# Rounding gate and up weights inside the top-four routing, and loading the sparse experts by an earlier signal in another slot order

## Chip, cores and metric

One core of a Trainium2 chip runs the whole program in one launch. The metric is the device time of one execution in microseconds (us); smaller is better. Of the kernel before there are three timed runs and one profiled execution.

## The reference

3327 tokens of 256 channels pass through four blocks, each added to its input: graph attention, attention with low-rank projections followed by a feed-forward block of experts, a graph convolution, and a second block of experts. The change touches the two blocks of experts.

The first one takes four of 16 experts for each token, and one shared expert for all:

```python
scores = jax.nn.sigmoid(x2 @ w_gate)
tw, ti = jax.lax.top_k(scores, TOP_K)
tw = tw / jnp.sum(tw, axis=-1, keepdims=True)
combine = jnp.sum(jax.nn.one_hot(ti, N_EXPERTS, dtype=x2.dtype) * tw[..., None], axis=1)
g = jnp.einsum('th,ehi->tei', x2, r_wg)
u = jnp.einsum('th,ehi->tei', x2, r_wu)
y = jnp.einsum('tei,eih->teh', jax.nn.silu(g) * u, r_wd)
routed = jnp.einsum('teh,te->th', y, combine)
```

The second one sends each token to two of 32 experts, with a bounded number of slots for each expert (`C = ceil(1.25 * 2 * tokens / 32)`, here 260):

```python
buf = jnp.zeros((N * C, D), x.dtype).at[dest].set(x_flat[token], mode='drop').reshape(N, C, D)
h = jax.nn.relu(jnp.einsum('ncd,ndh->nch', buf, W1) + b1[:, None, :])
o = (jnp.einsum('nch,nhd->ncd', h, W2) + b2[:, None, :]).reshape(N * C, D)
gathered = o[jnp.minimum(dest, N * C - 1)]
```

## The kernel before

The program is a row of stages. Each stage opens a block in which every engine runs its own list of instructions, ordered against the other engines by semaphores; at a block's end all engines meet, so the next block's first instruction waits for the last one of the block before. Tokens lie in T = 26 tiles of P = 128. A product of fp32 values is made of three fast ones: each operand is cut into a high part (ScalarE rounds it to fp32r with a Copy) and a remainder (VectorE subtracts the high part), and TensorE adds high x high, remainder x high and high x remainder.

**First block of experts.** `program` runs five blocks one after the other (lines 2495 to 2504). `normalise` leaves the tokens turned in `XT`. `route_four` (line 1517) multiplies them with the gate's weights on TensorE (line 1562, one accumulation for all 26 tiles), takes one `Exp` on ScalarE (line 1574), and finds the top four in one chain of VectorE (lines 1603 to 1615). Then TensorE turns the weights back (line 1568), ScalarE copies them to `rf_combT` (line 1578, 13 copies), and SyncE stores the whole in DRAM with one DMA (line 1550) and waits for it. `cut_tokens` (line 1619) cuts `XT` into `Xhi` and `Xlo` in 16 pieces. `cut_experts` (line 1640) loads the three weights of 17 experts (128 KB each) through a ring of four raw buffers and cuts them: SyncE issues three loads for one expert (lines 1659 and 1661) once VectorE has finished the expert four before, ScalarE rounds (line 1668), VectorE subtracts (line 1677). Only then `experts_dense` starts its products (line 1736).

**Second block of experts.** `conv_route` makes the convolution, chooses experts, and scatters the tokens' rows to slots of `slots_in` in DRAM. `experts_sparse` (line 2198) walks over 32 experts with 264 slots each, which lie as 3 groups of TOK = 88. Raw buffers make a ring of RAW = 4. In each step n:
- SyncE loads for one expert the slots `es_x`, `es_w1`, `es_w2` and the row `es_b2` spread over 88 partitions (lines 2257 to 2260). Load n waits until the bias of expert n - 4 is added (line 2255: `sp.wait_ge(biased, n + 1)`, a count that starts at 4).
- ScalarE rounds W2 of n and W1 of n + 1 (lines 2323, 2314; the latter waits for the whole load of n + 1), applies ReLU (2330), rounds the tokens of n + 1 (2318) and the hidden values (2335).
- VectorE makes the remainders (2362, 2345, 2349, 2367) and then adds the bias of n - 1 to its output (2356).
- TensorE does the first product of n (2284), turns the tokens of n + 1 (2275) and does the second product of n - 1 (2294).
- GpSimd's queue stores the output rows (2382).

In VectorE's list the bias of n - 1 stands behind the remainder of the hidden values of n:

```python
dve.wait_ge(hi_h, n + 1)
dve.tensor_tensor(hlo[s][:, :, :], h[s][:, :, :], hhi[s][:, :, :].bitcast(F32), ALU.subtract).then_inc(lo_h, 1)
if not first:
    bias(n - 1, (r - 1) % RAW)
```

`combine_two` (line 2389) gathers the rows of `slots_out` at the end.

## Time and profile before

| | us |
|---|---|
| three timed runs, median (lowest to highest) | 4120.57 (4117.59 to 4121.83) |
| the profiled execution | 4112.19 |
| its span, first to last instruction | 4110.8 |
| busy in the span: TensorE matmul | 3709.7 (90%) |
| VectorE | 2600.4 (63%) |
| ScalarE | 1702.0 (41%) |
| GpSimd | 1185.0 (29%) |

All starts are microseconds from the span's start. PE is TensorE's matmul, PEld its weight load, DVE is VectorE, ACT ScalarE, POOL GpSimd, SP SyncE; SPq and PEq are their sequencers. L1677 is line 1677 of the kernel. The end of a matmul is modelled, so matmuls that are pipelined overlap in the rows. PEclk is the granted clock of TensorE as a share of 2.4 GHz: 1.00 is that level and 0.50 is 1.2 GHz. The DMA share is the mean over 16 DMA engines. Buffer numbers are left out of names, so that `es_b` is both biases and `es_w` both weights.

### The profile page before, as it was taken

Reading aid. Unit: us, or ns where it says so; the run is one execution under the profiler, and the core shown is the slowest. Engines: PE = TensorE matmul, PEld = TensorE weight load, DVE = VectorE, ACT = ScalarE, POOL = GpSimd, SP = SyncE. Lnnn points to the kernel's source line nnn. Section 1 sums busy time; section 2 is a strip of 40 time slices with the busy share of each in tenths; the row PEclk is TensorE's granted clock in tenths of the full one; section 3 lists DMA queues with packets and bytes.
Section 4 is the critical chain, followed back from the end, with each engine's and each line's share of the span. In section 5 each row is a group of like instructions: output and inputs, shape, how many; then the busy total and the mean of one; then the engine's idle time right before and its main releaser. Section 6 shows DMA issues by size and latency. Waiting matters only on the chain. (4 is left out here: it accounts for less than half of the span.)

```text
span 4110.8 us, 67285 instructions
## 1 busy us (share of the span) xinstructions
PE 3709.7 (90%) x20044; PEld 2770.3 (67%) x20044; DVE 2600.4 (63%) x4677; ACT 1702.0 (41%) x2747; POOL 1185.0 (29%) x1044
## 2 busy tenths in 40 slices
PE   5999886899999999999999999999399999899580
PEld 4888752366666666666666666665299998799570
DVE  5888665867677676776767767644444444466464
ACT  3777542034334443433444443444333333344350
POOL 0000000033333433333433333444023332333115
PEclk9999898599999999999999999999599999899795
DMA  3333249110100101001010010000221211654473
GB/s 110 118 118 121 88 156 290 40 42 6 43 6 4 44 6 44 6 4 44 6 44 5 6 43 6 5 1 0 62 70 64 69 64 39 226 193 160 145 214 110
DMA packets 168629, 289.75 MB, mean 70 GB/s; under 512 B 47747, under 2 KB 144373, under 8 KB 159490
## 3 DMA queue, kind: packets, MB, share of 16 engines
q1 hardware_dynamic: 156348, 253.58, 19.9%
q0 software_dynamic: 12112, 34.08, 2.5%
q8 instruction: 87, 1.43, 0.1%
q14 instruction: 82, 0.67, 0.0%
HBM read 214.88 MB, written 72.97 MB: 70 GB/s over the span
## 5 line engine op out<-in xcount | busy, mean ns | idle before, releaser
L1350 ACT ACTIVATE at_P<-at_S 128x512 f32<-128x512 f32 x1352 | 808.9, 598 | 920.0 <-PE at_S L1397 805.3
L1223 DVE TENSOR_REDUCE at_part<-at_T 128x512 f32 (+1 forms) x1092 | 745.5, 690 | 407.5 <-PE at_T L1374 406.0
L1208 POOL TENSOR_TENSOR at_even<-at_even,at_P 128x512 f32<-128x512 f32 x568 | 735.2, 1294 | 806.1 <-ACT at_P L1350 799.7
L1412 PE MATMUL at_UR<-at_P,at_V 128*64 128x512 f32 x2496 | 598.9, 596 | 0.0
L1397 PE MATMUL at_S<-at_Qhi,at_Khi 98*128 (+1 forms) x1248 | 523.8, 420 | 1.4 <-ACT at_P L1350 1.4
L1397 PE MATMUL at_S<-at_Qlo,at_Khi 98*128 (+1 forms) x1248 | 488.9, 392 | 0.0
L1397 PE MATMUL at_S<-at_Qhi,at_Klo 98*128 (+1 forms) x1248 | 488.1, 391 | 0.0
L1374 PE MATMUL at_T<-at_Khi,at_Qhi 98*128 (+1 forms) x1092 | 425.3, 400 | 0.0
L1412 PEld LDWEIGHTS at_UR<-at_P,at_V 128*64 128x64 f32 x2496 | 182.6, 137 | 357.4 <-issue 331.8
L1236 DVE TENSOR_TENSOR at_odd<-at_odd,at_P 128x512 f32<-128x512 f32 x560 | 403.9, 721 | 26.4 <-ACT at_P L1350 6.3
L1397 PEld LDWEIGHTS at_S<-at_Qhi,at_Khi 98*128 98x128 f32 x1248 | 234.5, 188 | 124.8 <-issue 87.1
L620 PE MATMUL ga_acc<-Hf,ga_W 128*128 128x256 f32 x1352 | 310.6, 381 | 3.9
L1205 POOL TENSOR_TENSOR at_even<-at_P 128x512 f32<-128x512 f32 x56 | 72.1, 1288 | 760.0 <-ACT at_P L1350 392.7
L1789 POOL TENSOR_TENSOR ed_heavy<-ed_silu,ed_rows 128x256 f32<-128x256 f32 x208 | 153.6, 738 | 422.2 <-ACT ed_silu L1774 324.2
L620 PEld LDWEIGHTS ga_acc<-Hf,ga_W 128*128 128x128 f32 x1352 | 248.8, 190 | 38.9 <-issue 9.3
L1397 PEld LDWEIGHTS at_S<-at_Qlo,at_Khi 98*128 98x128 f32 x1248 | 234.2, 188 | 51.9
L1397 PEld LDWEIGHTS at_S<-at_Qhi,at_Klo 98*128 98x128 f32 x1248 | 235.0, 188 | 40.6
L1374 PEld LDWEIGHTS at_T<-at_Khi,at_Qhi 98*128 98x128 f32 x1092 | 204.7, 187 | 74.2 <-DVE at_part L1223 32.3
L1777 ACT ACTIVATE ed_ahi<-ed_a 128x256 fp32r<-128x256 f32 x221 | 92.3, 417 | 294.1 <-DVE ed_a L1822 294.1
L2023 PE MATMUL cr_acc<-Yhi,cr_hi 128*128 128x256 f32 x676 | 195.5, 289 | 15.2 <-DVE cr_lo L2109 15.2
L2023 PE MATMUL cr_acc<-Ylo,cr_hi 128*128 128x256 f32 x676 | 192.5, 285 | 0.0
L2023 PE MATMUL cr_acc<-Yhi,cr_lo 128*128 128x256 f32 x676 | 192.5, 285 | 0.0
(310 smaller groups left out, 6999.6 us busy)
## 6 DMA issues: line engine op xcount, KB each, us to landing
ga_adj<-in_adj_dram SPq DMA_DIRECT2D x26, 1664.0 KB, 6.8
cr_adj<-in_adjT_dram SPq DMA_DIRECT2D x26, 1664.0 KB, 7.3
ed_rows<-combine SPq DMA_DIRECT2D x52, 512.0 KB, 3.7
es_w<-in_L_ffn_W_dram SPq DMA_DIRECT2D x64, 256.0 KB
qc<-lu_hilo SPq DMA_DIRECT2D x32, 416.0 KB, 4.6
kc<-lu_hilo SPq DMA_DIRECT2D x32, 416.0 KB, 4.5
slots_in<-cr_zero POOLq DMA_DIRECT2D x11, 768.0 KB
es_x<-slots_in SPq DMA_DIRECT2D x32, 264.0 KB
```

Source lines behind the costliest of these rows:

```text
L620: done = pe.matmul(acc[s][:, :], W[g % 2][:, n, :], Hf[:, j, :], start=(j == 0), stop=(j == T - 1))
L1205: pool.tensor_tensor(even[:, :], Pr[slot_p(kind, 0)][:, :], Pr[slot_p(kind, 2)][:, :], ALU.add).then_inc(even_sum, 2)
L1208: pool.tensor_tensor(even[:, :], even[:, :], Pr[slot_p(kind, j)][:, :], ALU.add).then_inc(even_sum, 1)
L1223: dve.tensor_reduce(part[:, at, n:n + 1].rearrange("p a t -> p (a t)"), Tp[slot][:, :], AX.X, ALU.max).then_inc(top_part, 1)
L1236: dve.tensor_tensor(odd[:, :], odd[:, :], Pr[slot_p(kind, j)][:, :], ALU.add).then_inc(odd_sum, 1)
L1350: act.activation(Pr[slot_p(kind, j)][:, :], Sp[slot_s(kind, j)][:, :], ACT.Exp, scale=SCALE).then_inc(expd, 1)
L1374: done = pe.matmul(Tp[slot][:, :], Qhi[b][:, n * P:(n + 1) * P], Khi[b][:, bass.ds(kc * WIDE, WIDE)], start=True, stop=True)
L1397: done = pe.matmul(to[:, :], x[:, j * P:(j + 1) * P], y[:, from_q(c)], start=(n == 0), stop=(n == 2))
L1412: done = pe.matmul(Up[half * UP:(half + 1) * UP, :], V[b][:, j, :], Pr[slot_p(kind, j)][:, :], start=(j < 2), stop=(j >= T - 2))
L1777: act.activation(ahi[slot(e)][:, :], a[slot(e)][:, :], ACT.Copy).then_inc(hi_done, 1)
L1789: pool.tensor_tensor(heavy[slot(e)][:, :], silu[slot(e)][:, :], rows[n % 2][:, e % GROUP, :], ALU.mult).then_inc(weighed, 1)
L2023: done = pe.matmul(acc[s], a[s][:, j, :], y[:, j, :], start=(j == 0 and a is hi and y is Yhi), stop=(j == T - 1 and y is Ylo))
```

## The change

In the first block of experts, `route_four` takes over two of the cuts. Its SyncE list loads gate and up weights (not the down weights) of 17 experts behind the gate's own weights; ScalarE rounds them ahead of the `Exp`, VectorE subtracts ahead of its chain. ScalarE rounds the tokens behind the `Exp`, in 8 pieces, and VectorE subtracts behind its chain. The weights for the combination are stored in 13 pieces of 16 KB from a ring of four buffers instead of one DMA. `cut_tokens` and `cut_experts` are gone; a new block `cut_down` loads and cuts the down weights in seven parts.

In the second one, W1 and W2 of the first two experts are loaded by `conv_route` behind its last adjacency tile. Load n waits for the remainder of the hidden values of expert n - 4 (`lo_h`) instead of that expert's bias. The row b2 is no longer loaded with each expert: ScalarE's queue loads b1 and, in four parts, b2 of all experts at the start, and VectorE waits for a part before it needs it. The 264 slots of an expert are laid out with three consecutive slots to a partition (`(p q)`) instead of three groups of 88 (`(q p)`), in the loads and in the stores alike.

```diff
-def route_four(core, A, XT, combine):
+def route_four(core, A, XT, Xhi, Xlo, W, combine):
...
+    RAW = 4
+    x_high = core.sem("rf_x_high")
+    x_low = core.sem("rf_x_low")
+    raw_loaded = [core.sem(f"rf_raw_loaded{s}") for s in range(RAW)]
+    w_high = core.sem("rf_w_high")
+    w_low = core.sem("rf_w_low")
+    stored = [core.sem(f"rf_stored{s}") for s in range(4)]
...
-        combT = st.sb("rf_combT", [EXPERTS, NP])
+        combT = [st.sb(f"rf_combT{s}", [EXPERTS, 2 * P]) for s in range(4)]
...
-            sp.wait_ge(kept, T // 2 + 2)
-            sp.dma_start(combine, combT[:, :]).then_inc(stored, 16)
-            sp.wait_ge(stored, 16)
+            for e in range(ALL):
+                if e >= RAW:
+                    sp.wait_ge(w_low, 2 * (e - RAW + 1))
+                for n, name in enumerate(("wg", "wu")):
+                    source = A["L0_ffn_r_" + name][e] if e < EXPERTS else A["L0_ffn_sh_" + name]
+                    sp.dma_start(raw[e % RAW][:, n, :].rearrange("p (k i) -> p k i", k=KD),
+                                 source.rearrange("(k p) i -> p k i", p=P)).then_inc(raw_loaded[e % RAW], 16)
+            for i in range(T // 2):
+                sp.wait_ge(kept, i + 3)
+                sp.dma_start(combine[:, 2 * i * P:2 * (i + 1) * P], combT[i % 4][:, :]).then_inc(stored[i % 4], 16)
+            for s in range(4):
+                sp.wait_ge(stored[s], 16 * len(range(s, T // 2, 4)))
...
+            for x in range(ALL):
+                act.wait_ge(raw_loaded[x % RAW], 32 * (x // RAW + 1))
+                for n, name in enumerate(("wg", "wu")):
+                    act.activation(W[name][0][:, x, :], raw[x % RAW][:, n, :], ACT.Copy).then_inc(w_high, 1)
             act.wait_ge(prod, 1)
             act.activation(e[:, :, :], logits[:, :, :], ACT.Exp, scale=-1.0).then_inc(expd, 1)
+            for c in range(NCH):
+                cols = slice(c * CH, (c + 1) * CH)
+                act.activation(Xhi[:, :, cols], XT[:, :, cols], ACT.Copy).then_inc(x_high, 1)
             act.sem_inc(kept, 2)
             for i in range(T // 2):
                 act.wait_ge(turned, i + 1)
-                act.activation(combT[:, 2 * i * P:2 * (i + 1) * P].rearrange("e (s p) -> e s p", p=P),
+                if i >= 4:
+                    act.wait_ge(stored[i % 4], 16 * (i // 4))
+                act.activation(combT[i % 4][:, :].rearrange("e (s p) -> e s p", p=P),
                                turn[i % 2][0:EXPERTS, :, :], ACT.Copy).then_inc(kept, 1)
...
+            for x in range(ALL):
+                for n, name in enumerate(("wg", "wu")):
+                    dve.wait_ge(w_high, 2 * x + n + 1)
+                    dve.tensor_tensor(W[name][1][:, x, :], raw[x % RAW][:, n, :], W[name][0][:, x, :].bitcast(F32), ALU.subtract).then_inc(w_low, 1)
...
-def cut_tokens(core, tag, XT, Xhi, Xlo):
...
+            for c in range(NCH):
+                cols = slice(c * CH, (c + 1) * CH)
+                dve.wait_ge(x_high, c + 1)
+                dve.tensor_tensor(Xlo[:, :, cols], XT[:, :, cols], Xhi[:, :, cols].bitcast(F32), ALU.subtract).then_inc(x_low, 1)
+            dve.wait_ge(x_low, NCH)
+            dve.wait_ge(w_low, 2 * ALL)
-def cut_experts(core, A, W):
...
+def cut_down(core, A, W):
+    PARTS = [(0, 3), (3, 6), (6, 9), (9, 12), (12, 14), (14, EXPERTS), (EXPERTS, ALL)]
+    loaded = [core.sem(f"cd_loaded{n}") for n in range(len(PARTS))]
+    hi_done = core.sem("cd_hi_done")
+    lo_done = core.sem("cd_lo_done")
+    high, low = W
+        down = st.sb("cd_raw", [P, ALL, D])
+        @block.sync
+        def _(sp):
+            for n, (a, b) in enumerate(PARTS):
+                source = A["L0_ffn_sh_wd"].unsqueeze(1) if a == EXPERTS else A["L0_ffn_r_wd"][a:b, :, :].rearrange("e p c -> p e c")
+                sp.dma_start(down[:, a:b, :], source).then_inc(loaded[n], 16)
+            for n, (a, b) in enumerate(PARTS):
+                act.wait_ge(loaded[n], 16)
+                act.activation(high[:, a:b, :], down[:, a:b, :], ACT.Copy).then_inc(hi_done, 1)
+            for n, (a, b) in enumerate(PARTS):
+                dve.wait_ge(hi_done, n + 1)
+                dve.tensor_tensor(low[:, a:b, :], down[:, a:b, :], high[:, a:b, :].bitcast(F32), ALU.subtract).then_inc(lo_done, 1)
+            dve.wait_ge(lo_done, len(PARTS))
...
+RAW, PRE = 4, 2
...
+        self.w1 = [st.sb(f"es_w1{r}", [P, KD, HID]) for r in range(PRE)]
+        self.w2 = [st.sb(f"es_w2{r}", [P, KD, D]) for r in range(PRE)]
+        self.loaded = [core.sem(f"es_loaded{r}") for r in range(RAW)]
...
+            for r in range(PRE):
+                sp.dma_start(early.w1[r][:, :, :], A["L1_ffn_W1"][r, :, :].rearrange("(k p) h -> p k h", p=P)).then_inc(early.loaded[r], 16)
+                sp.dma_start(early.w2[r][:, :, :], A["L1_ffn_W2"][r, :, :].rearrange("(k p) h -> p k h", p=P)).then_inc(early.loaded[r], 16)
...
-        LOADS = 4
+        LOADS = 3
...
-                sp.wait_ge(biased, n + 1)
                 one = bass.ds(n, 1)
-                sp.dma_start(x[r][:, :, :], buf[bass.ds(n * STRIDE, STRIDE), :].rearrange("(q p) c -> p q c", p=TOK)).then_inc(loaded[r], 16)
-                sp.dma_start(w1[r][:, :, :], A["L1_ffn_W1"][one, :, :].rearrange("n (k p) h -> p (n k) h", p=P)).then_inc(loaded[r], 16)
-                sp.dma_start(w2[r][:, :, :], A["L1_ffn_W2"][one, :, :].rearrange("n (k p) h -> p (n k) h", p=P)).then_inc(loaded[r], 16)
-                sp.dma_start(b2[r][:, :], A["L1_ffn_b2"][one, :].broadcast_to([TOK, D])).then_inc(loaded[r], 16)
-
-            sp.dma_start(b1[:, :, :], A["L1_ffn_b1T"]).then_inc(b1_in, 16)
+                since(sp, lo_h, n - RAW + 1)
+                sp.dma_start(x[r][:, :, :], buf[bass.ds(n * STRIDE, STRIDE), :].rearrange("(p q) c -> p q c", p=TOK)).then_inc(loaded[r], 16)
+                if not first_round(n):
+                    sp.dma_start(w1[r][:, :, :], A["L1_ffn_W1"][one, :, :].rearrange("n (k p) h -> p (n k) h", p=P)).then_inc(loaded[r], 16)
+                    sp.dma_start(w2[r][:, :, :], A["L1_ffn_W2"][one, :, :].rearrange("n (k p) h -> p (n k) h", p=P)).then_inc(loaded[r], 16)
...
+            act.dma_start(b1[:, :, :], A["L1_ffn_b1T"]).then_inc(b1_in, 16)
+            part = E2 // 4
+            for n in range(4):
+                act.dma_start(b2[:, n * part:(n + 1) * part, :],
+                              A["L1_ffn_b2"][n * part:(n + 1) * part, :].unsqueeze(0).broadcast_to([TOK, part, D])).then_inc(b2_in[n], 16)
...
-                    done = dve.tensor_tensor(o[s][:, q, :], op[q][0:TOK, 0:D], b2[r][:, :], ALU.add)
+                    done = dve.tensor_tensor(o[s][:, q, :], op[q][0:TOK, 0:D], b2[:, bass.ds(n, 1), :].rearrange("p a c -> p (a c)"), ALU.add)
...
+                if isinstance(n, int) and 0 < n < 4:
+                    dve.wait_ge(b2_in[n], 16)
...
+            dve.wait_ge(b2_in[0], 16)
...
-                pool.dma_start(obuf[bass.ds(n * STRIDE, STRIDE), :].rearrange("(q p) c -> p q c", p=TOK), o[r % 2][:, :, :]).then_inc(stored[r % 2], 16)
+                pool.dma_start(obuf[bass.ds(n * STRIDE, STRIDE), :].rearrange("(p q) c -> p q c", p=TOK), o[r % 2][:, :, :]).then_inc(stored[r % 2], 16)
...
+            W = {name: (st.sb(f"mo_{name}hi", [P, ALL, D], F32R), st.sb(f"mo_{name}lo", [P, ALL, D], F32R))
+                 for name in ("wg", "wu")}
...
-                route_four(core, A, XT, combine)
-                cut_tokens(core, "ct", XT, Xhi, Xlo)
-            W = {name: (st.sb(f"mo_{name}hi", [P, ALL, D], F32R), st.sb(f"mo_{name}lo", [P, ALL, D], F32R))
-                 for name in ("wg", "wu", "wd")}
-            cut_experts(core, A, W)
+                route_four(core, A, XT, Xhi, Xlo, W, combine)
+            W["wd"] = (st.sb("mo_wdhi", [P, ALL, D], F32R), st.sb("mo_wdlo", [P, ALL, D], F32R))
+            cut_down(core, A, W["wd"])
...
+            ahead = ExpertBuffers(core, st)
```

## Rows read from the trace of the kernel before

**Rows 1.** Busy time by stretch: PE, PEld, DVE, ACT, POOL; then PEclk, DMA share, GB/s.

```profile
2894.00:2918.00 24.00, 22.17 (x104) 22.06 (x104) 0.38 (x1) 1.28 (x2) 0.56 (x1) 0.54 0.01 1
2955.00:2986.00 31.00, 0.00 (x0) 0.00 (x0) 18.64 (x51) 17.48 (x51) 0.00 (x0) 0.50 0.73 216
```

**Rows 2.** Timeline of TensorE, routing to first product: start, duration, instruction, idle before.

```profile
2895.80 22.17 PE L1562 MATMUL rf_logits<-rf_w,mo_XT 128*128 128x16 f32 x104 [3.05 <-DMA rf_w<-in_L_ffn_w_gate_dram]
2934.24 6.75 PE L1568 MATMUL rf_turn<-ident,rf_comb 128*16 128x128 f32 x26 [16.28 <-DVE rf_comb L1615]
2986.36 0.55 PE L1736 MATMUL ed_gu<-mo_Xhi,mo_wghi 128*128 128x256 f32 x1 [45.37 <-DVEq L1793]
```

**Rows 3.** Timeline of VectorE in the same stretch: end of the chain, tokens' remainders.

```profile
2933.59 0.59 DVE L1615 TENSOR_TENSOR rf_comb<-rf_comb,rf_total 128x416 f32<-128x416 f32 x1
...
2946.11 8.36 DVE L1636 TENSOR_TENSOR mo_Xlo<-mo_XT,mo_Xhi  x16 [11.92 <-ACT mo_Xhi L1629]
```

**Rows 4.** Timeline of SyncE's queue: gate's weights, then one expert's three loads.

```profile
2894.05 0.43 SPq L1548 DMA_DIRECT2D rf_w<-in_L_ffn_w_gate_dram  x1
...
2955.02 0.41 SPq L1661 DMA_DIRECT2D ce_raw<-in_L_ffn_r_wg_dram  x1
2955.48 0.46 SPq L1661 DMA_DIRECT2D ce_raw<-in_L_ffn_r_wu_dram  x1
2955.99 0.46 SPq L1659 DMA_DIRECT2D ce_raw<-in_L_ffn_r_wd_dram  x1
```

**Rows 5.** Instructions of lines 1668, 1677, 1578, 2314: ns min/median/max, first and last start.

```profile
L1668 ACT ACTIVATE mo_wghi<-ce_raw x17: 416/417/417, 2958.2 to 2983.5; 128x256 fp32r<-128x256 f32 x17
...
L1677 DVE TENSOR_TENSOR mo_wdlo<-ce_raw,mo_wdhi x17: 417/419/421, 2960.0 to 2985.3; 128x256 fp32r<-128x256 f32 x17
...
L1578 ACT ACTIVATE rf_combT<-rf_turn x13: 373/374/374, 2934.9 to 2941.0; 16x256 f32<-16x256 f32 x13
...
L2314 ACT ACTIVATE es_w1hi<-es_w x32: 614/631/632, 3836.7 to 4006.9; 128x512 fp32r<-128x512 f32 x32
```

**Rows 6.** DMA issues of the whole run: count, KB each, median us to landing.

```profile
cr_adj<-in_adjT_dram SPq DMA_DIRECT2D x26, 1664.0 KB, 7.3
...
at_Qlo<-qr SPq DMA_DIRECT2D x42, 64.0 KB, 1.9
...
combine<-rf_combT SPq DMA_DIRECT2D x1, 208.0 KB, 3.4
```

**Rows 7.** Waits from 3700 us on: total us, times, longest us.

```profile
ACT es_w1hi L2314 <- DMA es_b<-in_L_ffn_b_dram: 80.8, 29, 25.2
...
PE es_turn L2275 <- DMA es_b<-in_L_ffn_b_dram: 51.5, 28, 21.5
...
ACT cr_hi L2051 <- PE cr_acc L2023: 30.6, 9, 5.7
```

**Rows 8.** Waits of SyncE's queue from 3600 us on.

```profile
SPq L2257 <- DVE es_o L2356: 99.2, 28, 11.6
```

**Rows 9.** Timeline of TensorE in `experts_sparse`: turnings of two consecutive steps.

```profile
3985.54 0.67 PE L2275 MATMUL es_turn<-ident,es_x 88*128 88x88 f32 x6 [1.22 <-DMA es_b<-in_L_ffn_b_dram]
...
3990.69 0.67 PE L2275 MATMUL es_turn<-ident,es_x 88*128 88x88 f32 x6 [0.76 <-DMA es_b<-in_L_ffn_b_dram]
```

**Rows 10.** Busy time by stretch in `experts_sparse`, columns as in rows 1.

```profile
3837.00:3846.00 9.00, 5.51 (x27) 4.98 (x26) 3.93 (x6) 5.17 (x10) 0.00 (x0) 0.50 0.89 240
3856.00:3866.00 10.00, 7.16 (x39) 6.95 (x38) 4.31 (x9) 3.55 (x7) 1.11 (x2) 0.66 0.62 185
3920.00:3960.00 40.00, 32.12 (x267) 30.02 (x268) 25.72 (x51) 22.75 (x46) 6.28 (x8) 1.00 0.68 206
```

**Rows 11.** Timeline of ScalarE: casts of W1 of experts 0 and 7.

```profile
3836.75 0.63 ACT L2314 ACTIVATE es_w1hi<-es_w 128x512 fp32r<-128x512 f32 x1 [25.17 <-DMA es_b<-in_L_ffn_b_dram]
...
3877.30 0.63 ACT L2314 ACTIVATE es_w1hi<-es_w 128x512 fp32r<-128x512 f32 x1 [1.90 <-DMA es_b<-in_L_ffn_b_dram]
```

**Rows 12.** Timeline of SyncE's queue: first instruction of `experts_sparse`.

```profile
3829.62 0.33 SPq L2262 DMA_DIRECT2D es_b<-in_L_ffn_b1T_dram  x1
```

More of the change, by code:

```diff
@@ L1526, in route_four @@
     kept = core.sem("rf_kept")
-    stored = core.sem("rf_stored")
+    RAW = 4
[5 more added lines that the diff above has]
+    stored = [core.sem(f"rf_stored{s}") for s in range(4)]
     with Stage(core) as st:
         w = st.sb("rf_w", [P, KD, EXPERTS])
+        raw = [st.sb(f"rf_raw{s}", [P, 2, D]) for s in range(RAW)]
         e = st.sb("rf_e", [P, T, EXPERTS])
@@ L1913, with __init__, conv_route @@
 NOWHERE = 1e6
-def conv_route(core, A, dis, Yhi, Ylo, XM, buf, slot_to, slot_from, weight, bypass):
+RAW, PRE = 4, 2
+class ExpertBuffers:
+    def __init__(self, core, st):
+        self.w1 = [st.sb(f"es_w1{r}", [P, KD, HID]) for r in range(PRE)]
+        self.w2 = [st.sb(f"es_w2{r}", [P, KD, D]) for r in range(PRE)]
+        self.loaded = [core.sem(f"es_loaded{r}") for r in range(RAW)]
+def conv_route(core, A, dis, Yhi, Ylo, XM, buf, slot_to, slot_from, weight, bypass, early):
     PAIRS = T // 2
@@ L2195, in _, with experts_sparse @@
             dve.wait_ge(positioned, PAIRS)
-def experts_sparse(core, A, buf, obuf):
-    RAW = 4
-    loaded = [core.sem(f"es_loaded{r}") for r in range(RAW)]
+def experts_sparse(core, A, buf, obuf, early):
+    loaded, b1_in, b2_in = early.loaded, core.sem("es_b1_in"), [core.sem(f"es_b2_in{n}") for n in range(4)]
     x_turned = core.sem("es_x_turned")
@@ L2220, in experts_sparse @@
         x = slots(RAW, "x", [TOK, NT, D])
-        w1, w2 = slots(RAW, "w1", [P, KD, HID]), slots(RAW, "w2", [P, KD, D])
-        b2 = slots(RAW, "b2", [TOK, D])
+        w1 = early.w1 + [st.sb(f"es_w1{r}", [P, KD, HID]) for r in range(PRE, RAW)]
+        w2 = early.w2 + [st.sb(f"es_w2{r}", [P, KD, D]) for r in range(PRE, RAW)]
         b1 = st.sb("es_b1", [P, E2, KD])
+        b2 = st.sb("es_b2", [TOK, E2, D])
         xhi, xlo = slots(2, "xhi", [P, KD, STRIDE], F32R), slots(2, "xlo", [P, KD, STRIDE], F32R)
@@ L2229, in experts_sparse @@
         o = slots(2, "o", [TOK, NT, D])
-        b1_in = core.sem("es_b1_in")
         turn = st.ps("es_turn", [P, KD, 512])
@@ L2245, in steps, with first_round @@
                 step(n, n % RAW, False, n == E2 - 1)
+        def first_round(n):
+            return isinstance(n, int) and n < PRE
         def since(engine, sem, value):
@@ L2517, in program @@
                     conv_project(core, A, XT, degree, dis, Yhi, Ylo)
-                conv_route(core, A, dis, Yhi, Ylo, XM, buf, slot_to, slot_from, weight, bypass)
-            experts_sparse(core, A, buf, obuf)
+                conv_route(core, A, dis, Yhi, Ylo, XM, buf, slot_to, slot_from, weight, bypass, ahead)
+            experts_sparse(core, A, buf, obuf, ahead)
             combine_two(core, XM, obuf, slot_from, weight, bypass, out)
```

42 lines of the change are left out of this document (removed).

## The prediction, made before the change ran

> **What bounds the kernel now.** I read the stretches of the two blocks that the change touches, then the timelines in them, then the waits.
>
> The first block of experts is prepared in a row of blocks in which most engines stand still. From 2894 to 2918 TensorE is busy 22.17 of 24 us with the gate's product while VectorE and ScalarE work 0.38 and 1.28 us; from 2955 to 2986 both cut weights for about 18 us each and TensorE does nothing [rows 1]. The path goes gate product (2895.80 to 2917.97), VectorE's chain, turning back (from 2934.24), store, tokens, weights, first product at 2986.36, for which TensorE waited 45.37 us [rows 2]. VectorE's chain ends at 2933.59 + 0.59 = 2934.18, the tokens' remainders at 2946.11 + 8.36 = 2954.47 [rows 3], and the first weight is loaded at 2955.02, 0.55 us behind them [rows 4]. The last remainder ends at 2985.3 + 0.42 = 2985.7 [rows 5], 0.64 before the first product.
>
> In the second block the loads set the pace. W1 is cast for expert 0 at 3836.7 and for 31 at 4006.9 [rows 5]. ScalarE waits 29 times for a load, 80.8 us in all, and TensorE 28 times, 51.5 us; the first such waits, 25.2 and 21.5, are the start, so TensorE loses some 30 us, 1.1 a step [rows 7]. SyncE for its part waits 99.2 us for the bias [rows 8]. So a load is issued late, not slowly: its signal is the bias, which stands last in VectorE's step.
>
> **First block, step by step.** Gate and up move under the gate's product. SyncE issues the gate's weights first (0.43 us, as now), so TensorE starts as now. Behind them stand 34 loads; two issues take 2955.99 - 2955.02 = 0.97 us [rows 4], 17 experts 16.5. ScalarE needs 2 x 0.42 us an expert, VectorE the same [rows 5], so SyncE sets the pace. From first load to first cast it was 2958.2 - 2955.02 = 3.2 us; the last remainder comes at 2894.5 + 3.2 + 16.5 + 1.7 = 2915.9, 2.1 us ahead of the product's end at 2917.97. Cost nothing, covered by the product. `Exp` and VectorE's chain are queued behind the casts: if the pace were the old block's, (2985.3 - 2960.0) / 16 = 1.58 us, the end would be 2926.3 and the cost 8.3. I take nothing, since a third of the bytes and issues is gone; range 0 to 8.3.
>
> The tokens' casts lie beside VectorE's chain, their 8.36 us of remainders behind it, 2934.2 to 2942.5, beside 13 copies that now run from 2934.9 to 2941.4 [rows 5]. Nothing, if the store is later. It is now 3.4 us for 208 KB, landing at 2944.8; the smallest loads shown took 1.9 us for 64 KB [rows 6]. With a ring of four, copy 4 waits for store 0: three rounds of 0.37 + 0.2 + 1.9, then 0.37 and 1.9, end at 2944.6; with 3.4 for each store at 2950.6. I take no change (16 KB is nearer to 64 KB than to 208); range -0.2 to 5.8.
>
> The next block can load at 2944.8 + 0.55 = 2945.35 where it was 2955.02. It has the down weights alone, a third of the bytes. At the old pace by bytes that is 17 x 1.58 / 3 = 9.0 us; but there three issues of some 0.49 filled 1.46 of 1.58, with the DMA engines at 0.73, and now seven issues do, so I scale to the 0.89 seen in [rows 10]: 7.4. So 2945.35 + 3.2 + 7.4 + 0.84 (last cast and remainder) + 0.64 = 2957.4 for the first product. **Gain 29.0 us**, 27.4 at the old pace.
>
> **Second block.** The new signal is the remainder that stands just ahead of the bias of the expert before, so it comes one whole step earlier. Then TensorE's own work is next. It takes 3990.69 - 3985.54 - 0.76 = 4.39 us a step [rows 9], or by [rows 10] 32.12 us for 267 of 36 a step, 4.33. The DMA engines then move 264 + 512 in and 264 KB out each step, 1.065 MB: at 240 GB/s, the most seen here [rows 10], 4.44 us. I take 4.40. Now it is (4006.9 - 3877.30) / 24 = 5.40 [rows 5, 11]. **24 x 1.00 = 24.0 us**; 25.7 at 4.33; at the 216 GB/s of the old weight block [rows 1] a step is 4.93 and the gain 11.3.
>
> The start: SyncE is free at 3829.62 [rows 12]. Until the cast for expert 7 there must land eight token loads (2112 KB), six pairs of weights (3072), b1 and all of b2 (2848), beside four stores (1056): 9.31 MB, at 240 GB/s 38.8 us, from 3829.62 + 1.9, so 3870.3 against 3877.30. **Gain 7.0**. At 216 GB/s 2.6; at TensorE's pace from today's first cast, 3836.75 + 7 x 4.40 = 3867.6, 9.7. VectorE's new wait for b2's first part holds the first remainders and with them TensorE's first product; I count it inside the 38.8.
>
> Edits at nothing: the early W1 and W2 (1 MB, 4.4 us at 240 GB/s) beside the last adjacency tile, which lands in 7.3 us [rows 6] and whose cast waits up to 5.7 us for TensorE anyway [rows 7]; without that slack 4.4. Nothing stands behind them on SyncE's queue. Three slots to a partition make each piece of a token load or store three times as long (3 KB); no row shows one load at both lengths. Priced by the number of pieces, two thirds of the 1.1 us that 264 KB take at 240 GB/s would go from the DMA engines' 4.44, which leaves TensorE's 4.33, the end already named; a loss isn't seen where pieces are long (the adjacency tiles, 13 KB to a partition: 1664 KB in 7.3 us, 233 GB/s with the landing [rows 6]). I take nothing. VectorE's bias and GpSimd's stores keep their count. `conv_route` and `combine_two` keep their work.
>
> **Sum.** 29.0 + 24.0 + 7.0 = 60.0. Against the profiled execution, 4112.19, that is 4052.2; it lies 8.4 below the median of the runs, 4120.57, from which I count: 4060.
>
> **Rivals.**
> (a) The DMA engines bound the step: at 216 GB/s 29.0 + 11.3 + 2.6 = 42.9, so 4078. For it: at 0.68 busy they move 206 GB/s now [rows 10]; against it: 0.89 and 240 at the start. By the Trainium skill, DMA: Bandwidth & Descriptors, section Why a DMA increments its semaphore by 16 and not by 1, a copy uses the largest number of engines up to 16 that divides its slowest dimension, 11 for 88 partitions; then the token loads lie on 11 of 16, the busiest of which move 264/11 + 512/16 + 264/16 = 72.5 KB a step where the mean is 65, and a step would be 4.44 x 72.5 / 65 = 4.95. No view shows the engines singly.
> (b) b2 goes first: 2.92 MB in one go, 12.2 us, so that expert 0's tokens land behind it (another 1.1 us for 264 KB) at 3844.8; seven steps of 4.40 follow, one of them 3.0 longer at the lower clock (priced under e; the clock is 0.50 until 3846 now, [rows 10]): 3878.6 for expert 7, and the 7.0 becomes -1.3: 4069. Against it: nothing but the split of the DMA engines between two queues, which no view shows. By the same page, section Issuing engines are not separate DMA queues, loads issued by two engines share the same 16 DMA engines and interleave; by that b2 takes its bytes from the token loads, but does not go first.
> (c) The cover is too short: casts 8.3 and stores 5.8 late, 4074.
> (d) The loads don't come earlier in effect, each step stays 5.40: 29.0 + 2.6, 4089. Against it: the order in VectorE's list.
> (e) Slower: TensorE falls to its lower level, 1.2 GHz, through the second block. In the stretch 3856 to 3866, where TensorE worked 7.16 of 10 us, the granted clock was 0.66; with gaps of 0.76 to 1.22 it is 1.00 [rows 9, 10]. At 0.50 a matmul takes 5.51 / 27 = 0.204 us against 32.12 / 267 = 0.120, so a step has 36 x 0.084 = 3.0 more, 7.4: 24 x 2.0 = 48.0 and, for the first seven, 51.8 against 40.5, 11.3; less 29.0, so 4151. It decides if gaps as long as in that stretch come back each step, as when b2's burst holds every load; against it, the gaps shrink.
>
> **Numbers.** A measurement of this kernel tells 0.2%, some 8 us, from no change. Chances: forecast 0.58, (a) 0.15, (b) 0.10, (c) 0.10, (d) 0.04, (e) 0.02, and 0.01 that the clock falls in part of the steps and the sum is nil. Faster 0.96, same 0.02, slower 0.02. The best ends give 29.2 + 25.7 + 9.7 = 64.6, 4056; runs differ from one another and from the profiled one by up to 8.4, so the range goes to 4046. Above it takes in (a) to (c) with 2 us more, 4080; (d) and (e) are left out.
>
> **What would show it.** Gate and up cut before 2918 and `Exp` still at 2918; first product of the first experts near 2957; steps of 4.4 with waits of TensorE for loads near nothing; the cast for expert 7 near 3870 less the 29. Wrong: `Exp` later than 2919; waits of W1's cast for loads still 1 us or more a step, with the DMA share over 0.85 (that is a) or below (that is d); a clock under 1.00 in the second block's steady part.

## The result, and the profile after

The changed kernel takes 4049.94 us (median of four runs, 4048.05 to 4053.57); the kernel before, timed beside it, took 4119.08 (4114.44 to 4121.83). The ratio is 0.9843 with a 95% interval of 0.9831 to 0.9855: 60 to 70 us faster. The forecast was 4060 in a range of 4046 to 4080. The profiled execution took 4049.84, its span 4048.1 against 4110.8 before. In it the gate product of the first block starts 6.24 us later than before; work ahead of it isn't touched, so I compare stretches, not instants.

**First block.** Busy time by stretch, columns as in [rows 1]: the gate product, and the down weights alone.

```profile
2902.00:2924.00 22.00, 21.96 (x104) 21.96 (x104) 12.93 (x34) 13.01 (x35) 0.00 (x0) 0.51 0.71 203
...
2949.00:2961.00 12.00, 0.00 (x0) 0.00 (x0) 5.37 (x7) 4.83 (x7) 0.00 (x0) 0.55 0.59 186
```

VectorE and ScalarE now work 13 us each under the product where they had 0.38 and 1.28 [rows 1]. The stretch in which TensorE stands still for weights has shrunk from 31 to 12 us. TensorE's timeline, to set beside [rows 2]:

```profile
2902.04 22.13 PE L1578 MATMUL rf_logits<-rf_w,mo_XT 128*128 128x16 f32 x104 [3.07 <-DMA rf_w<-in_L_ffn_w_gate_dram]
2940.73 6.74 PE L1584 MATMUL rf_turn<-ident,rf_comb 128*16 128x128 f32 x26 [16.55 <-DVE rf_comb L1644]
2961.58 0.55 PE L1739 MATMUL ed_gu<-mo_Xhi,mo_wghi 128*128 128x256 f32 x1 [14.11 <-DVEq L1796]
```

From the product's start to the experts' first product it is 2961.58 - 2902.04 = 59.54 us; before it was 2986.36 - 2895.80 = 90.56. That is 31.0 us. The product has its old length, so what runs under it costs TensorE nothing. ScalarE's timeline shows how close the cover is:

```profile
2922.86 0.40 ACT L1592 ACTIVATE mo_wuhi<-rf_raw 128x256 fp32r<-128x256 f32 x1
2923.27 1.28 ACT L1594 ACT_TABLE_LOAD   x1
2924.57 0.52 ACT L1594 ACTIVATE rf_e<-rf_logits 128x416 f32<-128x416 f32 x1
```

The last cast ends at 2923.26, the product at 2924.17. The table load for `Exp` stands behind the casts, so `Exp` starts 0.40 us after the product. SyncE's queue and, by itself, the store among the DMA issues (count, KB each, median us to landing):

```profile
2900.75 0.46 SPq L1561 DMA_DIRECT2D rf_raw<-in_L_ffn_r_wg_dram  x1
...
2920.02 0.47 SPq L1561 DMA_DIRECT2D rf_raw<-in_L_ffn_sh_wu_dram  x1
2941.76 6.54 SPq L1565 DMA_DIRECT2D combine<-rf_combT  x13
2949.80 3.04 SPq L1669 DMA_DIRECT2D cd_raw<-in_L_ffn_r_wd_dram  x6
```

```profile
combine<-rf_combT SPq DMA_DIRECT2D x13, 16.0 KB, 1.4
```

The raw loads take 19.7 us to issue, the last of the 13 stores is issued at 2947.9 and lands 1.4 us later, 1 us behind the tokens' remainders (2948.28 on VectorE), and the next block loads at 2949.80.

**Second block.** Busy time by stretch: the first 23 us of `experts_sparse`, and 24 steps later on. Then the waits of the casts of W1 and of the turnings, as in [rows 7].

```profile
3803.00:3826.00 23.00, 6.62 (x36) 5.97 (x36) 3.83 (x6) 4.79 (x9) 0.00 (x0) 0.65 0.80 207
...
3848.00:3944.00 96.00, 96.00 (x858) 96.00 (x858) 84.98 (x168) 72.39 (x144) 12.49 (x24) 1.00 0.87 262
```

```profile
ACT es_w1hi L2332 <- DMA es_b<-in_L_ffn_b1T_dram: 21.6, 1, 21.6
...
PE es_turn L2293 <- DMA es_x<-slots_in: 17.8, 1, 17.8
...
ACT es_w1hi L2332 <- DMA es_w<-in_L_ffn_W_dram: 7.4, 1, 7.4
...
PE es_turn L2293 <- DMA es_w<-in_L_ffn_W_dram: 5.9, 1, 5.9
```

The 29 waits of ScalarE for loads have become three, all in the start (the third is 0.2 us; the first lies mostly ahead of the stage, as TensorE's 17.8 does). TensorE, busy 32.12 of 40 us before [rows 10], has no gap in 96 us. The casts of W1 of experts 0, 2, 7 and 31 on ScalarE's timeline:

```profile
3805.85 0.63 ACT L2332 ACTIVATE es_w1hi<-es_w 128x512 fp32r<-128x512 f32 x1 [21.60 <-DMA es_b<-in_L_ffn_b1T_dram]
...
3826.47 0.63 ACT L2332 ACTIVATE es_w1hi<-es_w 128x512 fp32r<-128x512 f32 x1 [7.39 <-DMA es_w<-in_L_ffn_W_dram]
...
3847.95 0.62 ACT L2332 ACTIVATE es_w1hi<-es_w 128x512 fp32r<-128x512 f32 x1
...
3944.93 0.61 ACT L2332 ACTIVATE es_w1hi<-es_w 128x512 fp32r<-128x512 f32 x1
```

A step is (3944.93 - 3847.95) / 24 = 4.04 us, before 5.40: 32.6 us over 24 steps. But expert 2's cast comes 24.2 us after SyncE's first load of the stage, though its own loads went out early:

```profile
3802.30 1.12 SPq L2277 DMA_DIRECT2D es_x<-slots_in  x3
3803.46 0.39 SPq L2279 DMA_DIRECT2D es_w<-in_L_ffn_W_dram  x1
3803.89 1.16 SPq L2280 DMA_DIRECT2D es_w<-in_L_ffn_W_dram  x1
```

The weights issued at 3803.46 and 3803.89 end the cast's wait at 3826.47, some 23 us later. From SyncE's first instruction to expert 7's cast it is 45.65 us, before 3877.30 - 3829.62 = 47.68 [rows 11, 12]: the start gained 2.0.

31.0 + 32.6 + 2.0 = 65.6; the rest between the two profiles (between the blocks 2.5 less, behind the last cast 0.7 less, ahead of the first product 6.24 more) brings that to the 62.7 by which the spans differ.

### The profile page after: what moved, and what is told of

The parts are those of the page before. It is cut to its first block and busy times, and to the rows that moved or that the text cites. A ratio compares the mean times of both kernels' runs of the same rounds, so it can differ in the third digit from the quotient of the medians.

```text
span 4048.1 us, 67083 instructions
## 1 busy us (share of the span) xinstructions
PE 3702.8 (91%) x20044; PEld 2770.6 (68%) x20044; DVE 2592.7 (64%) x4659; ACT 1700.3 (42%) x2729; POOL 1183.1 (29%) x1044
## 5 line engine op out<-in xcount | busy, mean ns | idle before, releaser
L1374 PEld LDWEIGHTS at_T<-at_Khi,at_Qhi 98*128 98x128 f32 x1092 | 204.7, 187 | 74.2 <-DVE at_part L1223 32.6
L1825 DVE TENSOR_TENSOR ed_a<-ed_heavy,ed_gu 128x256 f32<-128x256 f32 x208 | 87.6, 421 | 165.7 <-POOL ed_heavy L1792 165.6
```

Source lines behind the costliest of these rows:

```text
L1374: done = pe.matmul(Tp[slot][:, :], Qhi[b][:, n * P:(n + 1) * P], Khi[b][:, bass.ds(kc * WIDE, WIDE)], start=True, stop=True)
L1825: dve.tensor_tensor(a[slot(e)][:, :], source[:, :], gu[slot(e)][:, 1, :], ALU.mult).then_inc(acted, 1)
```

## The experiments

Each kernel was timed in five rounds (e7 has four timings) against the kernel before on the same chip. Three stretches are read from each profile: **A**, from the gate product's start to the dense experts' first product (TensorE's timeline); **B**, from SyncE's first instruction in `experts_sparse` to the cast of W1 of expert 7 (ScalarE's timeline); **C**, the step, a 24th of the time from that cast to the one of expert 31.

| kernel | median us | ratio to before, 95% | A | B | C |
|---|---|---|---|---|---|
| before | | 1 | 90.56 | 47.68 | 5.40 |
| changed | 4049.94 | 0.9843, 0.9831 to 0.9855 | 59.54 | 45.65 | 4.04 |
| e1_first_alone | 4085.67 | 0.9915, 0.9901 to 0.9928 | 59.88 | 46.7 | 5.67 |
| e2_wait_biased | 4084.31 | 0.9913, 0.9899 to 0.9926 | 58.61 | 53.45 | 5.20 |
| e3_slots_strided | 4056.05 | 0.9844, 0.9831 to 0.9858 | 59.25 | 48.16 | 4.03 |
| e4_b2_each | 4045.34 | 0.9818, 0.9804 to 0.9833 | 59.40 | 36.35 | 4.25 |
| e5_no_prefetch | 4056.23 | 0.9849, 0.9835 to 0.9862 | 59.01 | 50.6 | 4.06 |
| e6_one_store | 4057.19 | 0.9848, 0.9835 to 0.9862 | 61.81 | 47.34 | 4.04 |
| e7_casts_behind | 4068.64 | 0.9880, 0.9865 to 0.9895 | 77.41 | 46.40 | 4.05 |
| e8_b2_behind | 4051.69 | 0.9834, 0.9821 to 0.9848 | 59.73 | 46.18 | 4.05 |
| e9_burst_80_8 | 4047.01 | 0.9836, 0.9819 to 0.9852 | 59.54 | 45.31 | 4.04 |
| e10_each_80_8 | 4038.67 | 0.9813, 0.9797 to 0.9828 | 59.08 | 34.12 | 4.14 |
| e11_each_pre3 | 4043.36 | 0.9823, 0.9806 to 0.9840 | 59.18 | 36.50 | 4.25 |
| e12_burst_1kb | 4054.05 | 0.9837, 0.9824 to 0.9851 | 58.85 | 43.75 | 4.04 |

A is 58.6 to 59.9 in all kernels that have the changed first block as it is. B is 45.65, 46.40 and 47.34 in the three that have the changed second block as it is (changed, e6, e7), C 4.04 to 4.05; for B differences under some 2 us mean nothing. The old second block has no fixed step either: before and e1 run the same code in it, at 5.40 and 5.67 (granted clock from 3880 to 4000 1.00 in before, 0.94 in e1).

**The two halves apart.** e1 has the changed first block and the old second one (functions `conv_route` and `experts_sparse` of before).

> The first block's change alone (casts inside the routing, combine stored in 13 pieces); graph convolution and sparse experts as before. My theory: the stretch from the gate product's start to the first product of the dense experts stays at 59.5 us as in the changed kernel (before 90.6), nothing moves behind it, so 4119.1 - 31.0 = 4088 us (4085 to 4091), ratio 0.9925. The rival (the gain of the second block is worth more than its own stretch, because the first block's casts cost or give back something later) expects 4095 or more, or 4080 or less.

A is 59.88 and the ratio 0.9915: 30 to 41 us less, in whose interval the 31 lie. So about half of the gain is the first block's and is not given back later. e2 takes back one line of the second block:

```diff
-                since(sp, lo_h, n - RAW + 1)
+                sp.wait_ge(biased, n + 1)
```

> The changed kernel with the sparse experts' loads waiting for the bias of the expert four before again, and nothing else undone. My theory (the earlier signal is what shortens the step): loads go out about 4.8 us later against the cast that needs them, so their lead of 8.2 us falls to some 3.4, they land late, casts of W1 and turnings wait for loads again, step 4.8 to 5.4 instead of 4.04, 24 x 0.8 to 1.4 = 19 to 33 us: 4069 to 4083 us. Rival (taking the bias rows off the loads and the longer pieces are what shortens it): step at most 4.2, 4050 to 4054 us.

4084 us, one above the interval named, and a step of 5.20. Its waits over 120 us of steps, the last line from SyncE's queue:

```profile
ACT es_w1hi L2332 <- DMA es_w<-in_L_ffn_W_dram: 36.0, 23, 3.2
...
PE es_turn L2293 <- DMA es_w<-in_L_ffn_W_dram: 18.6, 14, 2.4
...
SPq L2277 <- DVE es_o L2379: 78.9, 23, 6.1
```

The old waits are back, with bias rows off the loads, long pieces and early weights all in place. Of the 1.36 us that a step lost, 1.16 come back with the one line; the other 0.20 is less than the 0.27 between the two profiles of the old block. In B the line costs 7.8 as well: 24 x 1.16 + 7.8 = 35.6 us, all that the second block had gained (34.6) and one more. The other edits of this block, without the line, give nothing that can be told: on the same chip, beside the same runs of before, e2 took 4084.31 us and e1, which has none of them, 4085.67.

**Length of the pieces.** e3 lays the slots out as before, `"(q p) c -> p q c"` in place of `"(p q) c -> p q c"` in the load and the store.

> The changed kernel with slots laid out as before (pieces of 1 KB instead of 3 KB for the loads of x and the stores of o), nothing else undone. My theory (TensorE sets the step, the DMA engines have room at a share of 0.87): step 4.04 to 4.15, 4050 to 4053 us, no difference that this can tell. Rival (the DMA engines are near their limit and short pieces put them over it): step 4.4 or more, share at 0.95, 4058 us or more.

The step is 4.03 and the ratio that of the changed kernel. The median lies 3 us above the interval expected; beside the ratios that is no difference. Stretch of 90 us in its steady part:

```profile
3855.00:3945.00 90.00, 90.00 (x805) 90.00 (x804) 79.55 (x156) 68.22 (x135) 18.02 (x23) 1.00 0.93 265
```

To move 265 GB/s the DMA engines are busy at 0.93 with pieces of 1 KB; with 3 KB they move 262 at 0.87. So in the steps the longer piece saves DMA time that nobody waits for. In the start it is waited for. With pieces of 1 KB expert 1's cast, the second of the stage, waits for its tokens and comes 14.6 us after SyncE's first load (3805.33), where it came at 5.8:

```profile
3819.91 0.63 ACT L2332 ACTIVATE es_w1hi<-es_w 128x512 fp32r<-128x512 f32 x1 [8.33 <-DMA es_x<-slots_in]
```

Expert 2's weights, later still (cast at 26.5 us), hide most of that: B is 48.16, 0.8 above the highest of the three kernels that are alike.

**The cover in the first block.** e7 puts ScalarE's 34 casts behind the last copy (line 1603), VectorE's remainders behind the tokens' ones, and SyncE's loads of experts 4 to 16 behind the stores.

> The changed kernel with the gate and up weights' casts on ScalarE moved behind the last copy of the routing, their remainders on VectorE behind the tokens', and the loads of experts 4 to 16 on SP behind the stores; everything is still in the same stage. My theory (the gain of the first block is the cover that the gate product gives to these casts): 17 experts at 1.14 to 1.3 us stand uncovered, the stretch grows from 59.5 to 77 to 83 us, 4067 to 4074 us. Rival (the gain comes from fewer stages and from the tokens' remainders, the casts were cheap): stretch at most 66, 4056 us or less.

```profile
2973.63 0.55 PE L1743 MATMUL ed_gu<-mo_Xhi,mo_wghi 128*128 128x256 f32 x1 [32.05 <-DVEq L1800]
```

The gate product started at 2896.22 here, so A is 77.41: 17.9 us more than under cover. The work is the same and in the same block; its place under the product is worth 18 of the 31 us. e6 undoes the 13 small stores alone:

```diff
-                sp.dma_start(combine[:, 2 * i * P:2 * (i + 1) * P], combT[i % 4][:, :]).then_inc(stored[i % 4], 16)
...
+            sp.dma_start(combine, combT[:, :]).then_inc(stored, 16)
...
```

To make room for the whole tile, `score` and `comb` are kept in the place of `e`, and the float indices in that of the integer ones.

> The changed kernel with the combine weights stored once behind the last copy again instead of in 13 pieces (score, comb and the indices kept in place to make room for the whole tile). My theory (the smaller last piece lands sooner): 208 KB took 3.4 us from issue to landing, a last piece of 16 KB under 2, so the stretch from the gate product's start to the dense experts' first product grows from 59.5 to 60.9 to 61.6 us; 4050 to 4053 us, too little for the time to tell. Rival (the store's size is nothing): stretch 59.2 to 59.9.

A is 61.81, 1.9 to 3.2 above all others with this block and just above the interval named. The store is behind the last copy in both kernels; a piece of 16 KB lands in a median of 1.4 us, 208 KB took 3.4 [rows 6]. From the end of the last copy to the next block's first load it is 3.81 us here and 1.93 in the changed kernel, so 1.9 of the 2.3 us lie there. The time itself (0.9848) tells nothing here, as expected.

**What holds the start.** The burst is the four loads of b2 on ScalarE's queue, 2.9 MB at once. e4 drops it and loads the bias rows expert by expert behind each expert's other loads:

```diff
-                act.dma_start(b2[:, n * part:(n + 1) * part, :],
-                              A["L1_ffn_b2"][n * part:(n + 1) * part, :].unsqueeze(0).broadcast_to([TOK, part, D])).then_inc(b2_in[n], 16)
...
+                sp.dma_start(b2[:, one, :].rearrange("p a c -> p (a c)"), A["L1_ffn_b2"][one, :].broadcast_to([TOK, D])).then_inc(loaded[r], 16)
```

> The changed kernel with the bias rows loaded expert by expert again, behind each expert's other loads on SP's queue, each into its own place, and no burst on ScalarE's queue. My theory (the burst of 2.9 MB holds the loads of experts 2 and 3): SP's first load to expert 7's cast of W1 falls from 45.7 to 36 to 40 us; steady step 4.04 to 4.3 with 9% more bytes; together 4040 to 4050 us. Rival (the late loads are due to their own bytes or to SP, not to the burst): that stretch stays within 2 us of 45.7, the step grows with the bytes to 4.2 to 4.4, and the time is 4053 to 4060 us.

Casts of W1 of experts 2, 3 and 7, SyncE having begun at 3799.99, and a steady stretch:

```profile
3813.67 0.62 ACT L2333 ACTIVATE es_w1hi<-es_w 128x512 fp32r<-128x512 f32 x1
3820.18 0.61 ACT L2333 ACTIVATE es_w1hi<-es_w 128x512 fp32r<-128x512 f32 x1
...
3836.34 0.62 ACT L2333 ACTIVATE es_w1hi<-es_w 128x512 fp32r<-128x512 f32 x1
```

```profile
3850.00:3930.00 80.00, 79.60 (x680) 76.66 (x680) 67.53 (x130) 58.46 (x114) 9.89 (x19) 1.00 0.92 272
```

Expert 2 is cast at 13.7 us and not 24.2, expert 7 at 36.35 and not 45.65: without the burst the start is 9.3 us shorter. The steps pay 24 x 0.21 = 5.0 of that back. By itself this doesn't tell the burst's place from its bytes: with 206 GB/s over 36.35 us against 213 over 45.65, e4 moves 2.2 MB less in this stretch. In e8 the bytes stay: the four transfers are whole but go on SyncE's queue behind expert 3's loads, and VectorE waits for them directly ahead of the bias.

> The changed kernel with the same four bias transfers (2.9 MB) moved from ScalarE's queue to SP's, behind the loads of expert 3, and VectorE's waits for them put directly ahead of the bias additions. My theory (two queues share the engines, so the burst on the other queue holds the loads; on one queue it comes after them): casts of W1 of experts 2 and 3 at 11 to 15 us after SP's first load instead of 24 and 29, expert 4's at 22 to 28 since its loads now stand behind the burst, step 4.04, expert 31's at 134 to 139 instead of 142.6: 4041 to 4047 us. Rival (the bytes, not the queue): expert 2's cast stays at 20 or later, and nothing is gained.

```profile
3810.10 1.60 SPq L2284 DMA_DIRECT2D es_b<-in_L_ffn_b_dram  x4
...
3822.36 0.32 SPq L2277 DMA_DIRECT2D es_x<-slots_in  x1
3822.87 0.37 SPq L2279 DMA_DIRECT2D es_w<-in_L_ffn_W_dram  x1
3823.33 7.84 SPq L2280 DMA_DIRECT2D es_w<-in_L_ffn_W_dram  x1
```

```profile
3817.84 0.62 ACT L2337 ACTIVATE es_w1hi<-es_w 128x512 fp32r<-128x512 f32 x1
3822.58 0.62 ACT L2337 ACTIVATE es_w1hi<-es_w 128x512 fp32r<-128x512 f32 x1
3837.91 0.63 ACT L2337 ACTIVATE es_w1hi<-es_w 128x512 fp32r<-128x512 f32 x1 [11.20 <-DMA es_w<-in_L_ffn_W_dram]
```

Half of the expectation came out. Experts 2 and 3 are cast 12.1 and 16.8 us after SyncE's first load (3805.76), as expected; expert 4, whose loads were issued at 3818.42 behind the burst, at 32.15, later than the 22 to 28 expected, and the time, 4051.69 us, lies above the interval named. B is 46.18, so the burst was only moved: the loads ahead of it on the queue are early now, and the first one behind it is late. In e5 nobody's weights come early (`PRE = 0`).

> The changed kernel with no expert's weights loaded during the stage before (PRE = 0), nothing else undone. My theory (at the start of the sparse experts the DMA engines are the bound, burst and loads together): 1.05 MB more at 262 GB/s are 4.0 us, so SP's first load to expert 7's cast of W1 grows from 45.7 to 48.5 to 52 us, step as before at 4.04: 4052 to 4057 us. Rival (the burst alone sets when expert 2 lands, so the early weights of experts 0 and 1 hide nothing): stretch within 1.5 us of 45.7, 4049 to 4051 us.

```profile
3822.52 0.63 ACT L2332 ACTIVATE es_w1hi<-es_w 128x512 fp32r<-128x512 f32 x1 [38.99 <-DMA es_w<-in_L_ffn_W_dram]
```

Now expert 0 itself is cast 21 us after SyncE's first load (3801.57); B is 3.3 to 4.9 above the three kernels that are alike. The early weights of two experts are what lets anything start beside the burst.

**Why the burst is slow.** e9 and e10 split each bias transfer to 88 partitions into one to 80 and one to 8; e9 in the changed kernel's burst, e10 in e4's single rows.

```diff
+                for a, b in ((0, 80), (80, TOK)):
+                    act.dma_start(b2[a:b, n * part:(n + 1) * part, :],
...
```

> The changed kernel with each of the four bias transfers on ScalarE's queue split into one to 80 partitions and one to the other 8; the same bytes. Theory one (a transfer to 88 partitions is carried by 11 of the 16 DMA engines, one to 80 by all 16): the stretch of the burst moved 156 to 205 GB/s at a share of 0.71 to 0.81 where the steady steps moved 262; 2.9 MB at 262 instead of 193 GB/s are 4 us less, so SP's first load to expert 7's cast of W1 falls from 45.7 to 41 to 44 us: 4044 to 4048 us. Theory two (pieces of 1 KB out of the same source rows, or the two queues, set the burst's rate): the stretch stays at 45 to 47 us, 4049 to 4052 us.

> The kernel with the bias rows loaded expert by expert on SP's queue (step 4.25, share 0.92 at 272 GB/s), each of these loads split into one to 80 partitions and one to the other 8. Theory one (11 of 16 engines carry a transfer to 88 partitions, and they are what makes that step longer than TensorE's 4.04): step 4.04 to 4.15, 4040 to 4044 us. Theory two (bytes, or SP's issues, set it): step 4.2 to 4.4 with one issue more for each expert, 4045 to 4051 us.

A stretch of 18 us in the burst, first the changed kernel, then e9, then the steady stretch of e10:

```profile
3806.00:3824.00 18.00, 6.30 (x36) 5.64 (x34) 3.83 (x6) 4.64 (x9) 0.00 (x0) 0.69 0.83 210
```

```profile
3809.00:3827.00 18.00, 6.48 (x36) 5.83 (x36) 3.83 (x6) 4.57 (x9) 0.00 (x0) 0.69 1.04 221
```

```profile
3850.00:3930.00 80.00, 79.78 (x709) 79.47 (x708) 71.11 (x140) 59.82 (x119) 10.09 (x20) 1.00 0.94 279
```

In e9 the share (which adds up the packets' times and can pass 1) rises from 0.83 to 1.04, but the rate only from 210 to 221 GB/s, and B stays, as theory two has it: more engine time is spent on the same bytes. So 88 partitions are not what sets the burst's length, and what does is open. In e10 the split helps, as theory one has it: step 4.14 instead of 4.25, B 34.12 instead of 36.35 (hardly more than B's own spread), 4038.67 us; the interval of its ratio overlaps that of e4. This is the fastest kernel here; its interval ends at 0.9828, below the 0.9831 at which that of the changed kernel begins, though the two were not timed beside each other.

e11 adds a third expert's early weights to e4 (`PRE = 3`).

> The kernel with the bias rows loaded expert by expert on SP's queue, with the weights of three experts instead of two loaded during the stage before (the indices of the sparse routing kept in place to make room). My theory (until the first ring of four is full, the DMA engines set the start): 0.52 MB less at 262 GB/s are 2.0 us, expert 7's cast of W1 at 33.8 to 35.2 us after SP's first load instead of 36.4, step 4.2 to 4.3: 4042 to 4044 us. Rival (the ring's wait for the first remainder sets the start, not the bytes): the cast stays at 36 to 37 us, 4045 to 4047 us.

B is 36.50, C as in e4: no gain, against my theory. The lines of e4 above say why bytes weren't it: its casts of experts 2 and 3 have no wait for a load in front of them. That the ring's wait sets this start, as the rival has it, isn't shown by that, and the trace of e4 speaks against it too: from its first product (3808.18) to expert 7's cast TensorE has one gap, of 1.44 us. What is left is TensorE's own work, and part of it is slow: the granted clock is 0.50 up to expert 2's cast and 0.71 from there to expert 3's.

e12 spaces the bias tile's rows by 32 bytes, so that the burst goes in pieces of 1 KB.

> The changed kernel with the bias tile's rows 32 bytes apart, so that the burst on ScalarE's queue goes in pieces of 1 KB and not of 8 KB; bytes, queue and order the same. Theory two (the engines share by bytes, or the loads simply stand behind all that was issued earlier): expert 2's cast stays at 22 to 26, expert 7's at 44 to 47, 4048 to 4052 us.

```profile
3807.21 14.32 ACTq L2358 DMA_DIRECT2D es_b<-in_L_ffn_b_dram  x4
3821.63 0.63 ACT L2332 ACTIVATE es_w1hi<-es_w 128x512 fp32r<-128x512 f32 x1 [33.19 <-issue]
```

The casts tell nothing here. Issuing the four transfers held ScalarE for 14.32 us (1.98 in pieces of 8 KB), so expert 0's cast, the first instruction behind them, came at 14.9 us, and the rest followed from that. Expert 2's cast, at 22.8, had no load wait of its own, so when its weights landed can't be read. B, 43.75, lies in theory one's interval, the time, 4054.05 us, above both.

The packets of the two queues tell more. Here are 8 us in which both had work, in the changed kernel (3812 to 3820) and in e12 (3816 to 3824). q10 is ScalarE's queue, q1 SyncE's; the columns are packets, MB, and the packets' time as a share of 16 engines:

```profile
q10 hardware_dynamic: 175, 1.30, 62.5%
q1 hardware_dynamic: 170, 0.17, 9.4%
```

```profile
q1 hardware_dynamic: 704, 0.86, 40.6%
q10 hardware_dynamic: 711, 0.72, 34.7%
```

Both queues get through the same number of packets, whatever their length: 175 and 170, 711 and 704, and in e3 (3812 to 3820) 164 and 164. So the engines take the pieces of the two queues in turn, as theory one has it, and don't share by bytes. Beside pieces of 8 KB, loads in pieces of 1 KB got 0.17 MB where the burst got 1.30; beside pieces of 1 KB they got 0.86 to its 0.72. That is why expert 2's weights were late, and why in e3 expert 1's tokens were.

## Why the prediction was right, and where it was off

**First block, 29.0 forecast, 31.0 measured.** The cover holds (e7), but with 0.4 us to spare (last remainder 2923.74, product's end 2924.17) and not 2.1. SyncE issued one expert in 19.74 / 17 = 1.16 us where I had counted 0.97; one issue took 1.57, and now and then SyncE waited for the ring. I overlooked that the table load queues behind the casts too, which costs 0.37 (`Exp` begins 0.40 us after the product; in e7, without casts ahead of it, 0.03). The store is the term that was mis-sized: I took no change, from 1.9 us for 64 KB and three rounds of the ring. A piece lands in 1.4 us, no copy waits for the ring, and the next block loads 9.13 us after VectorE's chain where I had 11.17. The down weights took 11.78 from first load to first product; I had 12.05. With the product and VectorE's chain 0.25 longer together that is the difference: 2.04 + 0.27 - 0.25 = 2.06.

**Steady steps, 24.0 forecast, 32.6 measured.** The mechanism is the one named: the signal comes a step earlier (e2), and TensorE is next. The size of TensorE's own step was off: 4.40 taken, 4.04 measured. Both bounds that I set on it were too high, because both took busy time between gaps for work. The profile gives a matmul a modelled end. TensorE's timeline in the changed kernel:

```profile
3903.41 0.28 PE L2312 MATMUL es_op<-es_w2hi,es_hhi 128*88 128x256 f32 x1
3903.53 0.28 PE L2312 MATMUL es_op<-es_w2hi,es_hlo 128*88 128x256 f32 x1
3903.65 0.28 PE L2312 MATMUL es_op<-es_w2lo,es_hhi 128*88 128x256 f32 x1
```

One starts every 0.12 us and is given 0.28. Where TensorE runs on, that overlap vanishes in the busy time; at each gap, as I read these rows, the last one's tail of some 0.16 us stays in it and is missing from the idle time. Before, TensorE waited once a step (8 waits from 3920 to 3960), so one tail is about half of the 4.39 - 4.04 = 0.35. The first product of the step in [rows 9] shows another 0.10:

```profile
3988.20 0.39 PE L2284 MATMUL es_hp<-es_xhi,es_w1hi 128*128 128x264 f32 x1
3988.42 0.28 PE L2284 MATMUL es_hp<-es_xhi,es_w1lo 128*128 128x264 f32 x1
```

Its second matmul starts 0.22 us behind the first, in the changed kernel (3903.77) 0.12. Rows of a kernel that waits each step thus overstate its work: 32.12 us for 267 is 0.120 each, and 96.00 for 858 without gaps is 0.112, 4.03 for 36. The DMA side was off as well. I had taken 240 GB/s, the most seen before, as the most there is; 262 pass at a share of 0.87, 279 in e10. A rate seen at a share of 0.89 is no ceiling.

**Start, 7.0 forecast, 2.0 measured.** This is the step that failed. I took as the bound the time in which all bytes up to expert 7's cast pass, at 240 GB/s, with b2's burst inside that sum. The engines moved 213 over the 45.65 us, and at 213 the same sum gives 45.6. That this fits is no proof of it: the last 16.2 us, from expert 3's cast on (29.5 us), are four of TensorE's steps of 4.04 with no wait for a load. What was wrong is that the sum gave its bytes no order. Expert 2's weights were issued 1.2 and 1.6 us after SyncE's first load and landed some 23 us later, since their pieces of 1 KB took turns with the burst's of 8 KB (the packets above). Rival (b) named the burst but let it go ahead of expert 0's tokens alone; expert 0 was cast 3.55 us after SyncE's first load, thanks to its early weights, and the burst hit expert 2. e4 and e8 show that it is the burst, e5 what the early weights save. VectorE's new wait for the first part of b2, counted inside the sum, is there too:

```profile
3812.27 0.69 DVE L2368 TENSOR_TENSOR es_w1lo<-es_w,es_w1hi 128x512 fp32r<-128x512 f32 x1 [20.85 <-DMA es_b<-in_L_ffn_b_dram]
```

This first remainder comes 9.97 us after SyncE's first load, in e8, which waits for b2 later, 5.23; expert 2's weights land later still and hide it. The sum had no term for the clock either: from expert 2's cast to expert 3's it was 5.31 us, at a granted clock of 0.60.

By the Trainium skill, DMA: Bandwidth & Descriptors, section Queues, rings and completion order, each DMA engine takes turns between the queues that have work for it, a packet of several descriptors at a time. By that a queue of 8 KB pieces gets the larger part beside one of 1 KB and 3 KB pieces, if a turn takes as many pieces from the one as from the other. The equal counts of packets, 175 and 170, agree with it; how many pieces a turn takes doesn't show in them.

**The other rivals.** (a) was a step of 4.93 with the DMA engines as the bound; it is 4.04, and TensorE has no gap. The rule of the Trainium skill for the number of engines (DMA: Bandwidth & Descriptors, section Why a DMA increments its semaphore by 16 and not by 1), 11 for 88 partitions, gave 4.95; that time did not come, and it was worked out with 240 GB/s as well as with the 11. The packets agree with the 11 itself. ScalarE's queue has 540 in the changed kernel and 144 with b1 alone (e4), so 99 for each of the four transfers, 88 pieces and 11 more; in e9, with 592, it is 112 for an 80 and an 8, 88 pieces and 24 more, which is 16 + 8. That e10 takes 0.11 us off a step fits it too. (c), (d) and (e) did not occur: `Exp` is 0.40 late, the loads come earlier, and the clock is 1.00 throughout the steady part.

**The sum.** The three terms miss by 2.0 + 8.6 - 5.0 = 5.6, which would have made the 4060 a 4054.4. The other 4.5 lie within what runs of one kernel differ by (before: 4114.44 to 4121.83). Against e1's step of 5.67 (at a clock of 0.94) for the same old block, the steps gain 24 x 1.63 = 39 us and not 32.6, so that term may be missed by more. That the total is only 10 us off is in part luck: the misses of steps and start go opposite ways. All best ends together came to 4056, and the measured 4049.94 lies beyond them, because the step was below both bounds; only the 8.4 us that I added for runs that differ hold it in the range.
